# A two-layer graph kernel on one core: TensorE's register loads of the tiles' places moved within the chunk

## The diff under test

In layer one there are now two sets of fifteen registers; the set of a chunk is loaded during the chunk before it, behind the type products and two sixths of the pick, ahead of the edge products, and chunk 0's set is loaded ahead of all. In layer two there is one set of nine registers instead of ten (the tenth place is used in layer one alone), and the loads of the chunk's own places stand behind the pick of the next chunk's tile, ahead of the edge products. The end of layer two loads its places as before, nine for each chunk.

```diff
-            regs = [pe.alloc_register(f"{name}_at{i}") for i in range(PE_ROW)]
-            half_regs = [pe.alloc_register(f"{name}_half_at{i}") for i in range(HALF_ROW if layer == 0 else 0)]
-            ends = [[pe.alloc_register(f"{name}_end{k}_at{i}") for i in range(PE_ROW)] for k in range(2 if layer else 0)]
+            n_places = PE_ROW + HALF_ROW if layer == 0 else PE_ROW - 1
+            regs = [[pe.alloc_register(f"{name}_at{k}_{i}") for i in range(n_places)] for k in range(2 if layer == 0 else 1)]
+
+            def load_places(into, c):
+                n = min(n_places, PE_ROW)
+                pe.load(into[0:n], t.pe_row[0:1, bass.ds(c, 1), 0:n].rearrange("p a b -> p (a b)"))
+                if layer == 0:
+                    pe.load(into[n:], t.half_row[0:1, bass.ds(c, 1), :].rearrange("p a b -> p (a b)"))
+
+            if layer == 0:
+                load_places(regs[0], 0)
+            ends = [[pe.alloc_register(f"{name}_end{k}_at{i}") for i in range(PE_ROW - 1)] for k in range(2 if layer else 0)]
...
-                            pe.load(r, t.pe_row[0:1, bass.ds(CHUNKS - 2 + k, 1), :].rearrange("p a b -> p (a b)"))
-                    pe.load(regs, t.pe_row[0:1, bass.ds(c, 1), :].rearrange("p a b -> p (a b)"))
-                    if layer == 0:
-                        pe.load(half_regs, t.half_row[0:1, bass.ds(c, 1), :].rearrange("p a b -> p (a b)"))
+                            load_places(r, CHUNKS - 2 + k)
...
-                    at = [pe.snap(r, min_val=0, max_val=limit) for r, limit in zip(regs + half_regs, limits)]
+                        at = [pe.snap(r, min_val=0, max_val=limit) for r, limit in zip(regs[j % 2], limits)]
...
                     if picks_here:
                         pick_sixth(nth, j, 1)
+                    if layer == 0 and not (isinstance(c, int) and c == CHUNKS - 1):
+                        load_places(regs[1 - j % 2], c + 1)
                     if layer == 1 and not (isinstance(c, int) and c + 1 >= PICKED):
                         pick_rows(c + 1, 1 - j % 2)
+                    if layer == 1:
+                        load_places(regs[0], c)
+                        at = [pe.snap(r, min_val=0, max_val=limit) for r, limit in zip(regs[0], limits)]
```

## What the kernel has to compute

```python
def _rel_layer(h, src, dst, etype, norm, V, comp, loop_w, bias, activation):
    c = comp[etype]                                   # 8 coefficients per edge
    m = jnp.zeros((src.shape[0], out_dim), h.dtype)
    for b in range(num_bases):                        # 8 bases
        m = m + c[:, b, None] * (h @ V[b])[src]
    agg = jax.ops.segment_sum(m * norm, dst, num_segments=h.shape[0])
    out = agg + bias + h @ loop_w
    return jax.nn.relu(out) if activation else out
...
h = jnp.maximum(_layernorm(x), 0.0)
x = x + rel_layer_2(rel_layer_1(h))
h = jnp.maximum(_layernorm(x), 0.0)
x = x + gcn(h)                                        # two convolutions over the same edges
```

## Baseline

| | before |
|---|---|
| time, median of 3 runs | 2224.27 us |
| profiled execution: time, span | 2225.93 us, 2224.2 us |
| TensorE matmul busy | 1711.0 us (77%) |
| VectorE busy | 1540.5 us (69%) |
| GpSimd busy | 1399.8 us (63%) |
| ScalarE busy | 356.8 us (16%) |
| 400 to 800 us (layer one): TensorE, VectorE, GpSimd busy | 287.94, 330.17, 262.94 us, granted clock 0.85 |
| 1200 to 1500 us (layer two): TensorE, VectorE, GpSimd busy | 260.48, 200.99, 226.82 us, granted clock 0.92 |

### Profiler output for the unedited kernel

The page is one execution under the profiler, slowest core; times in us unless marked ns, Lnnn a source line. Parts: engine busy times, 40 slices in busy tenths (PEclk is TensorE's granted clock), DMA queues, the critical chain, the costliest instruction groups (busy, mean ns, idle before and its releaser), DMA issues. The chain is left out here.

```text
span 2224.2 us, 40804 instructions
## 1 busy us (share of the span) xinstructions
PE 1711.0 (77%) x12305; PEld 1281.1 (58%) x12306; DVE 1540.5 (69%) x2196; ACT 356.8 (16%) x869; POOL 1399.8 (63%) x1527
## 2 busy tenths in 40 slices
PE   1287777677776777677773998888999989977998
PEld 1265565556555655565552766666666666665655
DVE  6688888888888888888856776666666657632443
ACT  2022212221222222222220110101110101010200
POOL 5777756665666666666405777777777777777100
PEclk7568888888888888888876999988999999978899
DMA  5222322232223222322212222222323232324453
GB/s 140 66 77 77 94 69 77 72 91 66 78 70 91 67 77 73 89 67 78 57 32 56 63 61 61 60 58 81 98 85 96 69 93 77 107 57 150 151 193 132
DMA packets 194039, 186.57 MB, mean 84 GB/s; under 512 B 109132, under 2 KB 166973, under 8 KB 193946
## 3 DMA queue, kind: packets, MB, share of 16 engines
q0 software_dynamic: 45760, 93.81, 15.4%
q1 hardware_dynamic: 140134, 87.49, 13.8%
q10 hardware_dynamic: 8052, 4.04, 0.6%
HBM read 159.75 MB, written 25.47 MB: 83 GB/s over the span
## 5 line engine op out<-in xcount | busy, mean ns | idle before, releaser
L803 POOL DMA_INDIRECT ring<-h_rows,rel_idx x1312 | 1253.0, 955 | 526.2 <-issue 375.3
L974 DVE TENSOR_TENSOR rel_pick<-rel_src_row,dve_bank 128x1664 bf16<-128x1664 int32 (+1 forms) x268 | 486.5, 1816 | 280.7 <-PE rel_ps_p L1176 134.2
L1246 PEld LDWEIGHTS rel_ps_z<-rel_C,ring 128*128 128x128 f32 x3100 | 408.2, 202 | 92.1 <-issue 76.8
L1246 PE MATMUL rel_ps_z<-rel_C,ring 128*128 128x56 f32 x3100 | 410.2, 281 | 60.9 <-DMA ring<-h_rows,rel_idx 54.6
L1344 ACT ACTIVATE rel_ZT<-rel_ps_z 128x304 f32 x292 | 114.2, 426 | 1099.0 <-PE rel_ps_z L1246 1097.4
L1189 PE MATMUL rel_ps_p<-rel_h_parts,rel_pick 128*128 128x384 bf16 x1150 | 277.9, 375 | 0.0
L1334 ACT ACTIVATE rel_A<-rel_ps_a 128x500 f32 x292 | 165.5, 603 | 550.2 <-PE rel_ps_a L1133 524.9
L1176 PE MATMUL rel_ps_p<-rel_h_parts,rel_pick 128*128 128x384 bf16 x1100 | 207.1, 350 | 54.9 <-DVE rel_h_parts L962 22.3
L1176 PEld LDWEIGHTS rel_ps_p<-rel_h_parts,rel_pick 128*128 128x128 bf16 x1100 | 111.8, 104 | 139.2 <-issue 72.4
L1176 PE MATMUL carried<-rel_h_parts,rel_pick 128*128 128x384 bf16 x1100 | 186.2, 326 | 4.1 <-DVE rel_pick L974 2.4
L556 PE MATMUL rel_ps_h<-V,rel_ZT 128*128 128x128 f32 x400 | 92.2, 423 | 113.1 <-issue 111.9
(11 more groups left out here) (227 smaller groups left out, 1765.4 us busy)
## 6 DMA issues: line engine op xcount, KB each, us to landing
ring<-h_rows,rel_idx POOLq DMA_INDIRECT x1312
A_slabs<-rel_A SPq DMA_DIRECT2D x25, 800.0 KB
A_slot<-A_slabs SPq DMA_DIRECT2D x25, 800.0 KB, 4.5
early_slot<-A_slabs SPq DMA_DIRECT2D x18, 896.0 KB, 6.6
rel_types<-edge_types SPq DMA_DIRECT2D x97, 100.0 KB
rel_src_row<-in_src_dram SPq DMA_DIRECT2D x134, 64.0 KB, 3.1
last_slot<-A_slabs SPq DMA_DIRECT2D x4, 512.0 KB, 5.4
ring<-h_rows,idx_table POOLq DMA_INDIRECT x118
```

Of the source, the lines that this page charges most:

```text
L803: g_.indirect_dma_start(ring[:, s * CHUNK + i, :], None, rows_in, bass.IndirectOffsetOnAxis(ap=idx[which][:, n:n + 1], axis=0)).then_inc(l ...
L974: v.tensor_tensor(pick[:, b0:b0 + n, :], src_row[s][:, :].unsqueeze(1).to_broadcast(shape), node_ids[:, b0:b0 + n].unsqueeze(2).to_broadca ...
L1246: ins = m_.matmul(bank(ps_z[s], NB)[:, :, bass.ds(at[i], TW)], ring[:, first + i, :], C[s][:, i, :, :], start=False, stop=(i == n - 1))
```

## Timing with the edit

New time over old: 1.0419, so slower.

The changed kernel took 2321.87 us, the median of ten runs (2304.08 to 2336.97), against 2224.08 us before (2222.59 to 2231.04): ratio of the means 1.0419, 95% interval 1.0383 to 1.0455, so 4.2% slower. The ten runs of the changed kernel differ with the granted TensorE clock: the fastest had a mean of 0.836, the slowest 0.822. The forecast was 2125 us.

What follows compares the result with a forecast made beforehand. It took TensorE's idle time at layer one's loads as the delay and GpSimd's pace as the limit once covered; between gains of some 75 and about 145 us it chose about 100, predicting 2125 us, 2075 to 2190 eight times in ten.

Steps and rivals of the forecast that it cites:

- The loads leave TensorE idle at the chunk's start: Layer one, chunk start: fifteen place loads hold TensorE idle 247 us for 83 chunks, 3.0 us each.
- If all the loads were covered: Layer one, upper case: GpSimd's pace becomes the limit; its 124.1 us wait for 83 chunks is gained, about 145 for 98.
- At the new place the loads would run while the array works: Layer one: the four products just ahead take 0.81 us; covering only that gains some 75 us over 98 chunks.
- A part of the long gap at a group's second chunk: Layer one, group's second chunk: gap near 4.9 us (98.4 us in 20), partly another wait that stays.
- Layer two would not move: Layer two: no gain; GpSimd idles mostly between its own gathers (139.9 us), TensorE at the loads only 15.4 us.
- The way to the slower side: Layer one: loads hold up the sequencer where VectorE waits for the last sixth; gap moves, 2240 us; slower by over 0.5%: 0.04.

## Afterwards

### Why the prediction was wrong

The main cause: in layer one the loads are as exposed behind the type products as they were at the chunk's start (TensorE idle 301.2 us, before 298.2), and the gap now stands right ahead of the edge products, which then run in good part at the lower TensorE clock (161 us of them instead of 20 us). Busy time of the same 6193 products went from 782.5 to 877.6 us, and that is 95 of the 98 us that layer one lost. Twelve added products of zeros per chunk, some 180 us of dead work in all, made the changed kernel 27 us faster when put directly ahead of the loads, where they fill the gap, and 232 us slower when put ahead of the type products, where they do not (2294.9 and 2553.8 against 2321.9 us).

Point by point:

- **The loads leave TensorE idle at the chunk's start, about 3 us each: right.** With layer one's loads left out TensorE has no gap of unnamed cause.
- **If all the loads were covered, about 145 us would be gained, since GpSimd's own pace becomes the limit: about right as a bound.** With layer one's loads left out the kernel took 2088.1 us, 139 us less than the 2227.0 us of the kernel before beside it, and GpSimd's wait for the type products fell from 124.4 us to 6.9 us in layer one.
- **At the new place the loads would run while the array works, with 0.8 us per chunk gained at the least: this step failed.** It counted the 0.81 us of products ahead of the new place as cover and gave the old place none. The old place had its own: averaged over the starts of the ten-place loads between 200 and 1120 us, the array had 1.21 us of issued work left before and 1.08 us after. Against that stand loads of 1.08 or 2.4 us and then 0.60 or 1.24 us. A move that keeps the cover equal moves the gap and does not close it.
- **A part of the long gap at a group's second chunk would be another wait and stay: the size was read rightly, the reason was not needed.** There the record of the load itself was long, 4.6 to 5.2 us once in each of 23 groups, so it was a load too; a gap of that length (5.44 us in one group) went with the loads to the new place.
- **The price of a product was taken as fixed: the omission that turned no gain into a loss.** The edge products went from 278 to 339 ns each, 212.6 to 281.4 us in all. With the loads put back to the chunk's start, still one chunk ahead, they were again 278 ns, and the kernel took 2264.9 us; the 38 us that stayed were mostly idle time (328.2 us), in which a wait for VectorE's picked row had grown from 1.4 to 51.9 us. The Trainium skill, "TensorE: Matmul & The Clock Gate", Part 1, says that the clock passes at half rate by default and that recent activity of the array releases it. The traces agree where the gap is filled: with idle time down from 301.2 to 189.5 us the mean granted clock in layer one is 0.86 instead of 0.76. The fall from 0.82 to 0.76 at equal idle time does not follow from that sentence alone.
- **Layer two would not move: right.** With layer two's part of the change alone the kernel took 2226.2 against 2225.6 us, and the wait for gathered rows took the place of the loads.
- **The way to the slower side named a gap that moves instead of closing: right in the first half.** It was priced at 2240 us because longer products were not in it, and a time slower by over 0.5% was given a chance of 4%, although the trace of the kernel before held the records of the loads, from which their cover could have been read.

What stays open: idle time and the number of loads are nearly the same before and after, and yet the clock is low for 561 us of layer one instead of 391. The clock's records show that its low stretches are not more but longer, 66 of 9.4 us on average after and 70 of 6.4 us before. Two to four us after the end of a chunk's loads the clock is low for 72% of the time before and 62% after; six to seven us behind that end it is low for 2% before and 50% after. So the products behind the new place leave the clock low for longer; the runs show that the place of the gap and what fills it decide, not by what rule the clock falls and rises. Where the 30 us of added idle time come from when the loads stand at the chunk's start one chunk ahead is read from the trace and was not tested.

### What to carry to other kernels

Before moving a load of registers, read from the records of the load and of the products how much issued work the array has left when the load starts, at the old place and at the new; only the difference is gained (here 1.21 us fell to 1.08). A gap that cannot be closed has a price in the products behind it: take their durations at both levels of the clock from the rows before it is moved. Where idle time is unchanged and busy time grows with the same instructions, look at the granted clock first.

### What the hardware showed unexpectedly

When the sequencer reached a load of places, the array had little issued work left: between 200 and 1120 us never more than 2.8 us, in any of the runs with loads. With twelve added products ahead of the loads it was mostly 2.68 us, with the type products and four products of the pick mostly 1.03 us. In the first case a load of 2.40 us was hidden in full, but not the shorter load behind it.

A load's time depends on where its row lies: in layer one ten places took 1.08 us for even chunks and about 2.4 us for odd ones, whose rows begin 40 bytes further on; five places took 0.60 us in every fourth chunk and 1.24 us in the others. In layer two, nine places took 0.85 or 2.17 us. Once per group a load was longer still (4.6 to 5.2 us before); these loads began 0.2 to 1.7 us after the SyncE queue had issued the store of a slab, but no run took the two apart.
